# A three-tap convolution on TensorE: six 256-column products for four outputs in place of four 512-column products for two

### Which function is being tuned?

```python
def attn(inputs, conv_w, conv_b, wq, ...):      # inputs [2, 4096, 4096]
    x = lax.conv_general_dilated(inputs, conv_w, window_strides=(1,), padding='SAME',
                                 dimension_numbers=('NWC', 'WIO', 'NWC')) + conv_b   # conv_w [3, 4096, 3072]
    q, k, v = jnp.split(x, 3, axis=-1)          # each 1024 wide
    ...                                         # causal attention in blocks of 128 tokens, 16 heads of 64
    return o @ proj_w + proj_b                  # back to 4096

x = x + _layernorm(attn(_layernorm(x), ...))
x = x + _layernorm(ffn(_layernorm(x), ...))     # gated, hidden 11008, low-rank terms
```

### What does the change do?

The Winograd scheme becomes 4 outputs from 6 products: the band matrix now gives six combinations for each quad of tokens, with windows of 31 quads instead of 57 pairs, and `vt` holds six planes of 256 columns. A block of output channels has 4 slabs of eight chunks, and a slab 48 matmuls of 256 columns, each product in a bank half full. Two products take raw taps; for the other four ScalarE multiplies the taps by 4, 4 and 2 (three operations of 1024 elements), and VectorE adds three times 2048 elements. At the end of a block ScalarE copies six half banks to SBUF, VectorE combines them in seven operations, and ScalarE scales and writes the four outputs. The raw slabs are twice as large (768 KB) and the first four are loaded at the last four windows. Rows, bytes of weights and everything behind the heads' projections are the same.

```diff
 NW = 9
-WP = 57
-XROWS = 8 * 2 * WP + 128
+WP = 31
+NPR = 6
+QT = 256
+XROWS = 8 * 4 * WP + 48
 
 
 A_ACT = (0, 2, 4, 5, 6)
 A_ACT_K = [k for k in range(16) if k % 8 in A_ACT]
 A_DVE_K = [k for k in range(16) if k % 8 in A_DVE]
 
-CJ = 8
+CJ = 4
 RAW_SLOTS = 4
-SUM_SLOTS = 3
+MUL_SLOTS = 3
+PLUS_SLOTS = 3
+HW_SLOTS = 4
 N_CONV = CC3 * CJ
...
-    vt = carve("vt", O_V, [128, 4 * DC * 512], BF16).rearrange("p (i c t) -> p i c t", i=4, c=DC)
+    vt = carve("vt", O_V, [128, NPR * DC * QT], BF16).rearrange("p (i c t) -> p i c t", i=NPR, c=DC)
     xq = carve("xq", O_X, [128, 8 * 1024], BF16).rearrange("p (c t) -> p c t", t=1024)
     xk = carve("xk", O_X + 16384, [128, 8 * 1024], BF16).rearrange("p (c t) -> p c t", t=1024)
     xv = carve("xv", O_X + 32768, [128, 8 * 1024], BF16).rearrange("p (c t) -> p c t", t=1024)
     xqkv = [xq, xk, xv]
     xw = [carve(f"xw{i}", O_X + i * 16384, [128, D], F32) for i in range(2)]
     xb = [carve(f"xb{i}", O_X + 32768 + i * 8192, [128, D], BF16) for i in range(2)]
-    raw = [carve(f"raw{i}", O_RAW + i * 3072, [128, 1536], BF16) for i in range(RAW_SLOTS)]
-    gsum = [carve(f"gsum{i}", O_SUM + i * 2048, [128, 1024], BF16) for i in range(SUM_SLOTS)]
-    ta = carve("ta", O_T, [128, 512], F32)
-    tb = carve("tb", O_T + 2048, [128, 512], F32)
+    raw = [carve(f"raw{i}", O_CRAW + i * 6144, [128, 3072], BF16) for i in range(RAW_SLOTS)]
+    wmul = [carve(f"wmul{i}", O_MUL + i * 4096, [128, 2048], BF16) for i in range(MUL_SLOTS)]
+    wplus = [carve(f"wplus{i}", o, [128, 2048], BF16) for i, o in enumerate((O_PLUS, O_PLUS + 4096, O_PLUS2))]
+    x05 = carve("x05", O_T, [128, 512], F32)
+    x13 = carve("x13", O_T + 2048, [128, 512], F32)
+    x24 = carve("x24", O_T + 4096, [128, 512], F32)
+    ts = carve("ts", O_T + 6144, [128, 512], F32)
...
         for w in range(NW):
-            p0, n = pairs_of(w)
-            rows = 2 * n + 2
+            p0, n = quads_of(w)
+            rows = 4 * n + 2
             pe.wait_ge(S["a_ap"], w + 1)
             for k in range(16):
                 bank = B[k % 8]
                         pe.wait_ge(S["a_ed"], wp * 6 + A_DVE_K.index(kp) + 1)
                 for q in range(2):
                     dc = 2 * k + q
-                    i = pe.matmul(bank[:, q * 4 * WP:q * 4 * WP + 4 * n],
+                    i = pe.matmul(bank[:, q * NPR * WP:q * NPR * WP + NPR * n],
                                   xb[w % 2][0:rows, dc * 128:(dc + 1) * 128],
-                                  band[0:rows, 0:4 * WP].rearrange("p (i t) -> p i t", t=WP)[:, :, 0:n],
+                                  band[0:rows, 0:NPR * WP].rearrange("p (i t) -> p i t", t=WP)[:, :, 0:n],
                                   start=True, stop=True)
...
         for cc in range(CC3):
-            bank = B[4 * (cc % 2):4 * (cc % 2) + 4]
             for j in range(CJ):
                 n = cc * CJ + j
-                w4 = raw[n % RAW_SLOTS].rearrange("p (g d m) -> p g d m", g=3, d=4)
-                u4 = gsum[n % SUM_SLOTS].rearrange("p (g d m) -> p g d m", g=2, d=4)
+                r3 = raw[n % RAW_SLOTS].rearrange("p (g d m) -> p g d m", g=3, d=8)
+                pl = wplus[n % PLUS_SLOTS].rearrange("p (g d m) -> p g d m", g=2, d=8)
+                mi = wmul[n % MUL_SLOTS].rearrange("p (g d m) -> p g d m", g=2, d=8)
                 pe.wait_ge(RS[n % RAW_SLOTS], 16 * (n // RAW_SLOTS + 1))
-                if j == 0 and cc >= 2:
-                    pe.wait_ge(S["cv_y"], cc - 1)
-                    pe.wait_ge(S["cv_z"], cc - 1)
-                for m, src in ((0, w4[:, 0]), (3, w4[:, 1]), (1, u4[:, 0]), (2, u4[:, 1])):
+                for o, (m, src) in enumerate(((0, r3[:, 1]), (5, r3[:, 0]), (1, pl[:, 0]), (2, mi[:, 0]),
+                                              (3, pl[:, 1]), (4, mi[:, 1]))):
+                    e = 6 * cc + o
+                    if j == 0 and e >= 8:
+                        pe.wait_ge(S["cv_t"], e - 7)
                     if m == 1:
-                        pe.wait_ge(S["gs"], n + 1)
-                    for d in range(4):
-                        dc = j * 4 + d
-                        i = pe.matmul(bank[m][:, :], src[:, d, :], vt[:, m, dc, :],
+                        pe.wait_ge(S["cp"], n + 1)
+                    if m == 2:
+                        pe.wait_ge(S["cn"], n + 1)
+                    for d in range(8):
+                        dc = j * 8 + d
+                        i = pe.matmul(B[e % 8][:, 0:QT], src[:, d, :], vt[:, m, dc, :],
                                       start=(dc == 0), stop=(dc == DC - 1))
+                    if m == 5:
+                        i.then_inc(S["c05"], 1)
+                    if m == 2 and j == CJ - 1:
+                        i.then_inc(S["c12"], 1)
                 i.then_inc(S["conv"], 1)
...
                     if g >= 4:
                         pe.wait_ge(S["cge"], g - 3)
                     elif g == 0:
-                        pe.wait_ge(S["cv_z"], CC3 - 1)
-                        pe.wait_ge(S["cv_y"], CC3 - 1)
+                        pe.wait_ge(S["cv_t"], 6 * CC3 - 6)
+                    elif g == 2:
+                        pe.wait_ge(S["cv_t"], 6 * CC3)
...
     def v_sums(ve, n):
-        w3 = raw[n % RAW_SLOTS].rearrange("p (g e) -> p g e", g=3)
-        u = gsum[n % SUM_SLOTS].rearrange("p (g e) -> p g e", g=2)
-        ve.wait_ge(RS[n % RAW_SLOTS], 16 * (n // RAW_SLOTS + 1))
-        if n >= SUM_SLOTS:
-            ve.wait_ge(S["conv"], n - SUM_SLOTS + 1)
-        ve.tensor_tensor(u[:, 1, :], w3[:, 0, :], w3[:, 1, :], op=ALU.add).then_inc(S["gs_u"], 1)
-        ve.wait_ge(S["gs_u"], n + 1)
-        ve.tensor_tensor(u[:, 0, :], u[:, 1, :], w3[:, 2, :], op=ALU.add).then_inc(S["gs_p"], 1)
-        ve.wait_ge(S["gs_p"], n + 1)
-        ve.tensor_tensor(u[:, 1, :], u[:, 1, :], w3[:, 2, :], op=ALU.subtract).then_inc(S["gs"], 1)
+        r, w, u = raw[n % RAW_SLOTS], wmul[n % MUL_SLOTS], wplus[n % PLUS_SLOTS]
+        odd = r[:, 2048:3072].unsqueeze(1).broadcast_to([128, 2, 1024])
+        w2b, u2b = [x.rearrange("p (g e) -> p g e", g=2) for x in (w, u)]
+        ve.wait_ge(S["cm"], n + 1)
+        ve.tensor_tensor(w[:, :], w[:, :], r[:, 0:2048], op=ALU.add).then_inc(S["ce"], 1)
+        if n >= PLUS_SLOTS:
+            ve.wait_ge(S["conv"], n - PLUS_SLOTS + 1)
+        ve.wait_ge(S["ce"], n + 1)
+        ve.tensor_tensor(u2b, w2b, odd, op=ALU.add).then_inc(S["cp"], 1)
+        ve.wait_ge(S["cp"], n + 1)
+        ve.tensor_tensor(w2b, w2b, odd, op=ALU.subtract).then_inc(S["cn"], 1)
 
     def v_conv_out(ve, cc):
-        bank = B[4 * (cc % 2):4 * (cc % 2) + 4]
-        y = xqkv[cc // 8][:, cc % 8, :].rearrange("p (t e) -> p e t", e=2)
-        ve.wait_ge(S["cv_t"], cc + 1)
-        ve.tensor_tensor(tb[:, :], ta[:, :], bank[2][:, :], op=ALU.add).then_inc(S["cv_a"], 1)
-        ve.wait_ge(S["cv_a"], 2 * cc + 1)
-        ve.tensor_tensor(ta[:, :], ta[:, :], bank[2][:, :], op=ALU.subtract).then_inc(S["cv_a"], 1)
-        ve.tensor_tensor(y[:, 0, :], tb[:, :], bank[0][:, :], op=ALU.add).then_inc(S["cv_y"], 1)
-        ve.wait_ge(S["cv_a"], 2 * cc + 2)
-        ve.tensor_tensor(y[:, 1, :], ta[:, :], bank[3][:, :], op=ALU.subtract).then_inc(S["cv_z"], 1)
+        ve.wait_ge(S["cv_t"], 6 * cc + 6)
+        if cc > 0:
+            ve.wait_ge(S["cv_z"], cc)
+        ve.tensor_tensor(ts[:, :], x13[:, :], x24[:, :], op=ALU.add).then_inc(S["cv_s"], 1)
+        ve.wait_ge(S["cv_s"], 2 * cc + 1)
+        ve.tensor_tensor(x24[:, :], x13[:, :], x24[:, :], op=ALU.subtract).then_inc(S["cv_s"], 1)
+        ve.wait_ge(S["cv_s"], 2 * cc + 2)
+        ve.scalar_tensor_tensor(x13[:, 0:QT], ts[:, QT:512], 0.125, ts[:, 0:QT], op0=ALU.mult,
+                                op1=ALU.add).then_inc(S["cv_u"], 1)
+        ve.scalar_tensor_tensor(x13[:, QT:512], x24[:, 0:QT], 0.125, x24[:, QT:512], op0=ALU.mult,
+                                op1=ALU.add).then_inc(S["cv_u"], 1)
+        ve.wait_ge(S["cv_u"], 2 * cc + 1)
+        ve.scalar_tensor_tensor(ts[:, 0:QT], ts[:, QT:512], 2.0, ts[:, 0:QT], op0=ALU.mult,
+                                op1=ALU.add).then_inc(S["cv_y"], 1)
+        ve.wait_ge(S["cv_u"], 2 * cc + 2)
+        ve.scalar_tensor_tensor(x24[:, 0:QT], x24[:, QT:512], 0.5, x24[:, 0:QT], op0=ALU.mult,
+                                op1=ALU.add).then_inc(S["cv_y"], 1)
+        ve.tensor_tensor(x13[:, :], x13[:, :], x05[:, :], op=ALU.add).then_inc(S["cv_y"], 1)
 
     def v_conv(ve):
         for cc in range(CC3):
             for j in range(CJ):
                 v_sums(ve, cc * CJ + j)
-                if j == 2 and cc > 0:
+                if j == 1 and cc > 0:
                     v_conv_out(ve, cc - 1)
         v_conv_out(ve, CC3 - 1)
...
+    def s_multiples(sc, n):
+        r, w = raw[n % RAW_SLOTS], wmul[n % MUL_SLOTS]
+        sc.wait_ge(RS[n % RAW_SLOTS], 16 * (n // RAW_SLOTS + 1))
+        if n >= MUL_SLOTS:
+            sc.wait_ge(S["conv"], n - MUL_SLOTS + 1)
+        sc.mul(w[:, 0:1024], r[:, 1024:2048], 4.0)
```

(137 more changed lines are left out.)

### What does the profiler show before the change?

One profiled execution on the slowest core, in us unless ns is written; L12 is line 12 of the kernel. 1 busy time (PEld: TensorE's weight loads), 2 busy tenths in 40 slices (PEclk: granted clock), 3 DMA queues, 4 the chain that ended last, 5 costly groups with the idle time before them and its releaser, 6 DMA issues.

```text
span 4616.3 us, 57129 instructions; the slowest of 8 cores (4606.9 to 4616.3 us)
## 1 busy us (share of the span) xinstructions
PE 4354.7 (94%) x20743; PEld 1986.9 (43%) x21157; DVE 1848.0 (40%) x3523; ACT 545.5 (12%) x1089; POOL 4.2 (0%) x11
## 2 busy tenths in 40 slices
PE   3899999889999999999999999999899999999994
PEld 2444444444444444444444444444344444344442
DVE  5444444559655554554555555555200000101002
ACT  5200000346001010010010010010000000000001
POOL 0000000000000000000000000000000000000000
PEclk7899999999999999999999999999999999999997
DMA  5233333437344444444444444444656555676654
GB/s 184 79 114 114 116 113 114 133 113 240 123 137 140 144 142 134 143 143 137 141 146 134 143 143 134 143 142 137 202 169 169 166 169 163 175 217 181 180 151 171
DMA packets 255181, 685.82 MB, mean 149 GB/s; under 512 B 25398, under 2 KB 33718, under 8 KB 244022
## 3 DMA queue, kind: packets, MB, share of 16 engines
q1 hardware_dynamic: 241484, 641.29, 46.6%
q10 hardware_dynamic: 13424, 40.85, 2.5%
HBM read 625.94 MB, written 56.10 MB: 148 GB/s over the span
## 4 chain that ended last, share of the span: by engine, by line
PE 90%; DMA 4%; DVE 3%; issue 2%; ACT 1%; SPq 0%; DVEq 0%; POOLq 0%; another core or an unknown queue 0%; ACTq 0%
PE bank L517 26%; PE bank L569 24%; PE bank L305 14%; PE bank L491 7%; PE bank L502 6%; PE bank L496 6%; DMA hring<-dn_s 3%; PE bank L458 2%; DVE st L633 1%; PE bank L389 1%; PE bank L325 1%; PE bank L524 1%; PE bank L281 1%; DMA hw<-qk_s 1%; DMA xw<-xs 0%
## 5 line engine op out<-in xcount | busy, mean ns | idle before, releaser
L517 PE MATMUL bank<-xln,usb 128*128 128x512 bf16 x5390 | 1195.8, 379 | 7.3 <-DVE usb L903 1.3
L517 PEld LDWEIGHTS bank<-xln,usb 128*128 128x128 bf16 x5504 | 538.5, 98 | 650.9 <-issue 1.8
L569 PE MATMUL bank<-hid1g,hring 128*128 128x512 bf16 x2692 | 606.5, 380 | 24.0 <-DMA hring<-dn_s 20.9
L569 PE MATMUL bank<-hid0g,hring 128*128 128x512 bf16 x2693 | 603.1, 380 | 15.0 <-DMA hring<-dn_s 12.0
L971 DVE COPY ffn<-bank 128x512 bf16<-128x512 bf16 x64 | 27.2, 424 | 1126.2 <-PE bank L589 1126.2
L569 PEld LDWEIGHTS bank<-hid1g,hring 128*128 128x128 bf16 x2752 | 267.1, 98 | 344.6 <-issue 33.7
L569 PEld LDWEIGHTS bank<-hid0g,hring 128*128 128x128 bf16 x2752 | 267.4, 98 | 332.3 <-issue 18.4
L305 PE MATMUL bank<-vt,raw 128*128 128x512 bf16 x1504 | 361.2, 380 | 4.0 <-DVE gsum L650 2.4
L305 PE MATMUL bank<-vt,gsum 128*128 128x512 bf16 x1506 | 360.4, 379 | 1.6
L901 DVE TENSOR_TENSOR usb<-rawb 128x512 bf16<-128x512 bf16 x344 | 145.5, 423 | 477.6 <-DMA rawb<-gu_s 296.2
L491 PE MATMUL bank<-sx,rawa 128*128 128x512 bf16 x1344 | 322.8, 380 | 3.9 <-DVE sx L801 1.9
(11 more groups left out here) (133 smaller groups left out, 2685.6 us busy)
## 6 DMA issues: line engine op xcount, KB each, us to landing
hring<-dn_s SPq DMA_DIRECT2D x640, 256.0 KB, 2.8
rawb<-gu_s SPq DMA_DIRECT2D x258, 512.0 KB, 3.7
rawa<-gu_s SPq DMA_DIRECT2D x172, 512.0 KB, 5.0
raw<-conv_s SPq DMA_DIRECT2D x192, 384.0 KB, 3.3
rawb<-gu_s SPq DMA_DIRECT2D x86, 544.0 KB, 5.3
hid_d<-hstage ACTq DMA_DIRECT2D x43, 512.0 KB, 2.7
xw<-xs SPq DMA_DIRECT2D x9, 2048.0 KB, 10.4
xh<-xs SPq DMA_DIRECT2D x16, 1024.0 KB, 8.5
```

Source lines behind the costliest of these rows:

```text
L517: m = pe.matmul(bank[:, :], u2(n, quad)[:, k * 128:(k + 1) * 128], rhs[:, 4 * i + k, :], start=(i == 0 and k == 0), stop=False)
L569: i = pe.matmul(B[dc % 2][:, :], w[:, ti * 128:(ti + 1) * 128], hch(t, k), start=(k == 0), stop=False)
```

### How long did it take before?

| what | value |
|---|---|
| median of 3 runs | 4620.56 us (4614.87 to 4646.45) |
| the profiled execution's span | 4616.3 us, slowest of 8 cores (4606.9 to 4616.3) |
| mean granted TensorE clock, all cores | 0.977 to 0.980 of full |
| TensorE matmuls busy | 4354.7 us (94%), 20743 |
| VectorE busy | 1848.0 us (40%), 3523 |
| ScalarE busy | 545.5 us (12%), 1089 |
| DMA | 685.82 MB, mean 149 GB/s |
| convolution's line (L305) on the chain that ended last | 14% of the span |

### What did the forecast say?

TensorE's columns were taken to bound the convolution. Terms: 4620 - 158 (fewer columns) + 3 (first slab's conversion) - 5 (narrower windows) = 4460 us; predicted 4463 us, 4440 to 4530 in 8 of 10 cases.

### What happened to the run time?

Change in run time: -3.4%.

| what | before | after |
|---|---|---|
| median of all runs, us | 4620.56 (5 runs, lowest 4614.87) | 4485.3 (5 runs, lowest 4456.15) |
| ratio after/before | | 0.9655, 95% interval 0.9604 to 0.9705 |
| profiled execution, span us | 4616.3 | 4456.7 (cores 4448.0 to 4456.7) |

The 4485.3 us contains executions in which some cores had a lower TensorE clock; the ratio leaves out the clearly disturbed ones. By it the change takes 159 us off 4620 (by the interval 136 to 183 us), and the two profiled spans differ by 159.6 us.

A forecast was written before the change was run, and what follows sets the result against it.

The forecast's parts named there:

- Pace of the narrow matmuls: Convolution on TensorE: 4608 matmuls of 256 columns, one every 110 ns if the 3 ns loss stays, 506 us.
- 506 + 3 said: Convolution stage: 506 us of matmuls plus about 3 us more waiting behind the first slab's conversion.
- Weight loads hide: Convolution's weight loads: stay hidden, since 128-column matmuls with new weights took 70 ns apiece, well below 110.
- VectorE stays below: VectorE's sums and combination in the convolution: 4.7 us per slab, close but below TensorE's 5.3 us.
- The way to a slower kernel: VectorE's 2048-element sums at one element per cycle: 7.6 us per slab, 4685 us in all; slower by over 1%: 0.03.
- ScalarE stays below: ScalarE's multiples and block-end operations in the convolution: about 4.2 us per slab, below TensorE's 5.3 us.
- The first slab's conversion: Start of the convolution: TensorE waits about 3 us more than before.
- The input stage gave back: Before the convolution: narrower windows, and a last one of 8 quads, save about 5 us.
- The last combination: End of the convolution: longer by 5 us, but covered by four banks of head work.

### Why was the prediction right?

The main cause of the measured gain: the convolution streams 4608 x 256 columns through TensorE in place of 3072 x 512, a quarter less, and TensorE stays the engine that sets the pace. The stage fell from 664.6 to 508.7 us, 155.9 of the 159.6 us between the two profiled executions. By the columns alone, 213.3 ns for 512, it would be 163.8 us; the other 7.9 us went to the larger number of matmuls and to the start of the stage. "A slab" below means 48 matmuls of 256 columns with the taps that they need, 5.22 us of TensorE's time.

- **Pace of the narrow matmuls.** The forecast took the loss between two 512-column matmuls (216 ns against 213 of columns) and added it to 256 columns: 110 ns. Measured are 108.8 ns, so the loss is 2.1 ns. With the sums left out and 192 columns a matmul came every 82.3 ns, again columns and 2.3 ns; that shows that columns set the pace. The old kernel with each matmul cut in two took 670.8 us for the same columns, 6.2 more than uncut: the narrow form is nearly free, and gives nothing by itself. The close total for the stage (506 + 3 said, 508.7 measured) has some luck in it: the pace was about 5 us better than said over 4608 matmuls, and about 4 us went to the start at a lower granted clock (0.69 in the first 9 us), for which the sum had no term of its own. The Trainium skill, "TensorE: Matmul & The Clock Gate", section "Back-to-back issue gap", gives N/2.4 + 2.5 ns for N columns, as the gap of isolated matmuls; the three widths agree with it (216, 108.8 and 82.3 ns against 215.8, 109.2 and 82.5), and here each matmul had a weight load of its own. For such a stream the same section gives about 131 ns at 512 columns; the kernel before took 216 ns, so that figure does not hold here.
- **Weight loads hide.** The forecast rested on 128-column matmuls at 70 ns apiece, each with its own weights. It held: in the changed kernel loads are busy for 90% and TensorE waits for nothing from 150 us to the end of the stage, and at 192 columns loads of 98 ns follow each other every 82.3 ns. The 70 ns were even too high: they came from busy time over count, and in the kernel before 16 of those 128-column matmuls (transposes, from 1024.8 us on) took 1.06 us, 56 ns from one to the next, each with a load of 98 ns. The Trainium skill, "TensorE: Matmul & The Clock Gate", section "LDWEIGHTS (loading the stationary operand)", puts a load of 128 columns at 128/1.2, about 107 ns; the traces show 98 ns, and in neither case is it the interval between two matmuls. Taken as the pace it would have looked right at 256 columns by chance, and only the 192-column kernel tells the two apart.
- **VectorE stays below.** It was put at 4.7 us a slab against TensorE's 5.3. The sums took 1.22 to 1.23 us (1.2 said), and its real room is 0.53 us of 5.22, so 4.69 us is what it needs with the gaps between dependent operations. That the two figures meet is partly luck: the three sums take 3.80 us from start to start (3.6 said, without the gaps), the combination 3.54 us a block or 0.89 us a slab (1.0 said), and the said terms add up to 4.6 and not to 4.7. With all multiples and sums taken out, TensorE's pace did not change (918 against 919 matmuls in 100 us). The way to a slower kernel, sums at one element per cycle, did not occur: the broadcast operand cost nothing (1226 against 1223 ns). The Trainium skill, "VectorE: DVE Perf Modes", section "The perf-mode tier table (the rule you actually need)", gives 1224 ns for such a sum of 2048 bfloat16 elements, and the trace agrees. The margin was real but small: with one more sum of 1.23 us a slab, TensorE waited for the sums, the stage grew by 69.3 us to 578.0, and nearly half of the gain was gone.
- **ScalarE stays below.** Said were 4.2 us a slab; it was busy for 75 to 76% of 5.22 us, 3.9 us. The four outputs of a block last 835 to 873 ns each where under 500 were allowed, but successive operations overlap: the outputs start about 0.6 us apart, and the multiples, 1.05 us long, start 0.95 us apart.
- **The small terms.** The first slab's conversion (its multiples and sums) costs 3.2 us (3 said): without multiples and sums the stage was 505.5 us. The input stage gave back 4.4 us (5 said), 3.6 of them behind the last window: from the last 48 transform matmuls' start to the convolution it took 9.95 us before and 6.38 us after. The last combination was said to be covered by head work, and behind the convolution TensorE waited for weights (6.0 us) and not for it. DMA brought 152 GB/s in the steady part (154 said). Not foreseen were 1.8 us in the heads' projections. TensorE's idle time in them is the same before and after, 6.5 us, though the longest, for weights, is 4.6 us where it was 3.0. Its matmuls for the queries are what grew, from 28.3 us busy at a mean of 379 ns to 30.0 us at 402 ns: the granted clock reads 0.83 from 660 to 680 us around the long wait, while it was 1.00 around the one before. That the longer wait brought the lower clock was not tested.
- **Sum.** 4460 us were worked out and 4463 said; the profiled execution has a span of 4456.7 us, and 0.9655 of 4620 is 4461.

### What carries over to other kernels?

When TensorE is paced by its columns, a scheme that trades columns for instructions, weight loads and work on other engines pays nearly the full share of the columns (here 155.9 of 163.8 us), as long as the slowest other engine stays below; in this case 256 and even 192 columns to each weight load were enough. Find the room of that other engine from its named waits, not from its busy share: here 85% busy left 10% of room, and at 93% the engine set the pace. Look too for waits that run in a circle: with VectorE at the pace, ScalarE waited for its combinations and then kept it waiting for the next multiples. Ask of an engine that is 90% busy beside another one whether its work is pipelined before taking it for the limit; one run with a smaller size tells.

### What was not expected of the hardware?

- Weight loads overlap one another: with 192 columns to a matmul, 1213 loads of 98 ns in 100 us is 119 us of loads, all with 128 rows and 128 columns.
- Dependent operations on VectorE leave about 0.1 us between them (10.0 us before 96 of them), and the trace counts this as neither busy nor a named wait. Independent ones overlap by 0.09 us: sums of 1.22 to 1.23 us start 1.33 us apart in the first case and 1.14 us in the second.
- ScalarE's final operations on 256 elements (float32 in, bfloat16 out at a step of four elements, with a bias) took 835 to 873 ns, while a plain copy of 256 float32 elements from PSUM took 372 ns, and a multiple of 1024 bfloat16 elements with step one 1047 to 1071 ns. Whether the step, the bias or the source makes the difference was not tried.
